# A graph kernel: relation edges parted by source tile, and ten tiles of the second hop summed beside the gathers

## The chip, the cores and the metric

One core of one Trainium2 chip runs the whole program. The metric is the device time of one execution in microseconds (us); several executions are timed, and one more is profiled.

## The reference

A graph of N = 3125 nodes with D = 256 features and E = 53,125 directed edges (25,000 pairs both ways and 3125 self loops), sorted by destination. Four layers follow each other, each as `x = x + layer(relu(layernorm(x)))`: a weighted neighbour sum with two dense products (sage), two graph convolutions (gcn), two hops of a normalised propagation, and two relational layers:

```python
def hops(x, W, b):                     # h starts as x; norm = dinv[src]*w*dinv[dst]
    h = x
    for _ in range(2):
        h = 0.5 * segment_sum(norm[:, None] * h[src], dst, N) + 0.5 * x
    return relu(h) @ W.T + b

def rgcn_layer(x, W, b, src, dst, edge_type):      # W: 8 x 256 x 256
    xt = einsum('ni,rio->rno', x, W)
    msg = relu(xt[edge_type, src] + b)
    return segment_sum(msg, dst, N)

h = relu(layernorm(x)); x = x + hops(h, W, b)
h = relu(layernorm(x)); x = x + rgcn_layer(rgcn_layer(h, W0, b0, ...), W1, b1, ...)
```

All data are fp32. Edge types (0 to 7), sources and destinations are drawn evenly.

## The kernel before

The nodes lie in 25 tiles of 128. The stages run in order: sorting edges into blocks and building the dense 3200 x 3200 weight and count matrices in DRAM beside the sage layer; `gcn1`, `gcn2`, `hop1`, `hop2` as dense sums; and four relation passes `rel1a`, `rel1b`, `rel2a`, `rel2b`. All engines' programs are written out by hand and meet through semaphores.

**The dense stages.** For each destination tile SyncE loads a row of 25 blocks (832 and 768 KB) into one of two places of `stream`, and PE multiplies each with the 25 tiles of the table (L992) into `agg`. In `hop2` each tile then goes through a chain: VectorE makes the rows in `post` (`hop2_rows`), PE turns them (`hop2_turn`), multiplies them with the hop weight (`rows_product`), VectorE adds to x and norms (`hop2_product`, with a root on ScalarE), PE turns the normed rows (`turn_normed`), ScalarE keeps them turned in `h_sb` (`copy_normed`), and PE makes relation products from them (`relations`, L870). The stage's order is that of `static_tiles`: a list of parts, each with a lag in tiles.

**Relation products and tables.** `y = rows @ W[r]` is made for pairs of relations (a 512-wide PSUM bank each), VectorE adds the bias into `y_sb` (L1510), ScalarE applies relu in place (L1182) and issues the store of 256 KB to a table in DRAM with a row per relation and node. Each of `hop2`, `rel1a`, `rel1b`, `rel2a` makes two pairs (four relations) for all 25 tiles: `hop2` relations 0 to 3 of layer 1, `rel1a` relations 4 to 7 of layer 1 with a lead of three tiles (`AHEAD`), `rel1b` relations 0 to 3 of layer 2 once a tile's layer-1 rows are ready, `rel2a` relations 4 to 7 of layer 2.

**The edges of the passes.** Beside `gcn1` the edges are parted: those with relation below `EARLY` = 4 come first, the others behind them from the next group of 512 on, both in order of destination. `rel1a` and `rel2a` go over the early edges, `rel1b` and `rel2b` over the late ones. The list has 420 chunks of 128 edges, 105 quads of four chunks, 210 pairs. The inputs give 52 early quads (208 gathers) and 53 late ones (212). GpSimd issues one indirect DMA per chunk (L767), which fetches 128 table rows of 1 KB into a ring of 32 chunks, `gathered`. Before a quad it waits for `table_ok`, which ScalarE raises once all stores that the half needs have landed (`allow`), and for `ring_free`. SyncE waits for landed quads in order and raises `pair_landed`.

**A visit.** For each destination tile PE and VectorE load the tile's first and last pair from `key_bounds` into registers (L431, L432), and go over its pairs (`over_pairs`): one visit, then a loop of four at a time, then up to three under conditions (L492 to L497). VectorE makes the one-hot of a pair (L1903), at most a few visits ahead of PE; PE multiplies one-hot and gathered rows for both chunks (L1097, two instructions per fp32 product, four per visit) into `agg`. A pair at a tile bound is visited twice. After a tile VectorE takes the sum out: `rel1a` to `t_sb` (L1880), `rel1b` adds the first half and writes the layer's rows (L1883), `rel2a` and `rel2b` add to x (L1885).

**The order of tiles in a pass** comes from `over_tiles`: per turn the parts (each a lag and a function), then the tile's visits. The first and last turns, in which some part is missing, are written out; the middle is a loop of two tiles. SyncE loads the weights of layer 2 for relations 0 to 3 behind `hop2`, ScalarE those for 4 to 7 behind its part of `rel1a`.

## Time and profile before

| | us |
|---|---|
| median of 3 runs | 4099.6 |
| lowest and highest run | 4083.5, 4114.0 |
| profiled execution | 4084.7 |
| its span, first to last instruction | 4082.9 |
| mean granted TensorE clock | 0.796 |

The profile is of one execution. Busy time counts an engine's data work; registers, branches and waits are not in it. "Issue" is idle time for which the profile shows no release. An engine whose name ends in q or ldq (DVEq, PEldq) is its sequencer: the scalar instructions between the data work. A releaser is inferred from the last semaphore event, so with a wait for several of them the name can be the wrong one. Stage bounds used below are 2248.6 us (first sum of `hop2`), 2640.1 (its last product), 3024.6, 3343.9 and 3702.6 (the last tile sums taken out of `rel1a`, `rel1b`, `rel2a`).

### The profile page before, as it was taken

What the parts mean: (1) busy time and instruction counts of PE and PEld (TensorE: products, weight loads), DVE (VectorE), ACT (ScalarE), POOL (GpSimd) and SP (SyncE); (2) the same over time, 40 slices, a digit from 0 to 9 for tenths busy, and PEclk for the clock granted to TensorE, in tenths of its full rate; (3) what the DMA queues carried; (4) which work ended last, traced back from release to release, by engine and by line L of the source; (5) the groups of instructions that cost most, each with busy time, mean ns of one, the idle gap of its engine ahead of it and who ended that gap; (6) DMA issues with size and microseconds to landing.
All of it is one profiled execution on the core that took longest, in us unless ns stands there. A gap on an engine that the chain in (4) does not pass through costs nothing.

```text
span 4082.9 us, 41847 instructions
## 1 busy us (share of the span) xinstructions
PE 2549.8 (62%) x11183; PEld 1820.8 (45%) x11184; DVE 1327.9 (33%) x2819; ACT 595.1 (15%) x1783; POOL 1638.6 (40%) x1701
## 2 busy tenths in 40 slices
PE   3202019999974111119999999957747786774445
PEld 2101018999962000006788777634434443443333
DVE  2201027888863000006311254323223332232112
ACT  0000015666630000000000011111101121110000
POOL 6675760000005777750000000056556636665553
PEclk7556559999987555559999999978878897887777
DMA  2000002222232000006875444344434434442232
GB/s 74 2 2 2 2 14 99 112 112 112 115 108 73 13 13 13 10 20 184 293 271 171 143 135 146 112 117 121 121 101 123 124 110 120 122 123 87 84 89 62
DMA packets 208108, 393.36 MB, mean 96 GB/s; under 512 B 52672, under 2 KB 141870, under 8 KB 207818
## 3 DMA queue, kind: packets, MB, share of 16 engines
q1 hardware_dynamic: 56004, 196.11, 14.2%
q0 software_dynamic: 66944, 111.48, 10.4%
q10 hardware_dynamic: 84998, 83.76, 6.0%
q8 instruction: 83, 1.36, 0.1%
q14 instruction: 79, 0.65, 0.1%
HBM read 244.89 MB, written 146.32 MB: 96 GB/s over the span
## 4 chain that ended last, share of the span: by engine, by line
PE 46%; issue 27%; another core or an unknown queue 10%; DVE 7%; DVEq 5%; POOL 2%; ACT 1%; DMA 1%; PEldq 1%; PEld 0%; SPq 0%; ACTq 0%; POOLq 0%
PE agg L992 13%; PE agg L1097 8%; PE y L870 7%; PE agg L934 6%; PE agg L988 4%; PE y L911 4%; POOL gathered L767 2%; PE prod L855 2%; DVEq L1903 1%; DVE onehot L1903 1%; PE y L914 1%; DVEq L432 1%; DMA gathered<-table_rel,idx_rel 1%; DVEq L431 1%
## 5 line engine op out<-in xcount | busy, mean ns | idle before, releaser
L767 POOL DMA_INDIRECT gathered<-table_rel,idx_rel x840 | 805.3, 959 | 1442.6 <-ACTq L1338 909.7
L1097 PE MATMUL agg<-gathered,onehot 128*128 x2072 | 625.1, 450 | 412.9 <-issue 272.5
L1097 PEld LDWEIGHTS agg<-gathered,onehot 128*128 128x128 f32 x2072 | 434.1, 222 | 605.1 <-issue 548.7
L1903 DVE SCALAR_TENSOR_TENSOR onehot<-iota,keybase,edges 128x256 f32<-128x256 f32 x518 | 240.3, 484 | 827.8 <-issue 333.1
L751 POOL DMA_INDIRECT edges_parted<-parted,pos_u x416 | 425.0, 1022 | 184.2 <-issue 131.1
L712 POOL DMA_INDIRECT edges_bucketed<-edges,pos_u x416 | 401.3, 965 | 205.9 <-issue 125.6
L988 PE MATMUL agg<-gathered,stream 128*128 128x384 bf16 x625 | 163.9, 389 | 495.7 <-issue 477.9
L870 PE MATMUL y<-rel_sb,turned 128*128 128x512 f32 x600 | 305.3, 657 | 91.4 <-issue 62.6
L934 PE MATMUL agg<-h_sb,stream 128*128 128x257 f32 x1250 | 338.3, 395 | 6.8 <-ACT t_sb L1242 6.8
L988 PEld LDWEIGHTS agg<-gathered,stream 128*128 128x128 bf16 x625 | 65.0, 106 | 594.1 <-issue 565.1
L911 PE MATMUL y<-gathered,rel_sb 128*128 128x128 f32 x1300 | 238.9, 293 | 63.1 <-ACT t_sb L1242 39.7
L992 PE MATMUL agg<-t_sb,stream 128*128 128x256 f32 x1250 | 273.7, 379 | 0.0
L992 PE MATMUL agg<-gathered,stream 128*128 128x256 f32 x1250 | 271.0, 380 | 0.0
L911 PEld LDWEIGHTS y<-gathered,rel_sb 128*128 128x128 f32 x1300 | 221.3, 195 | 88.2 <-ACT t_sb L1242 26.4
L992 PEld LDWEIGHTS agg<-gathered,stream 128*128 128x128 f32 x1250 | 238.4, 191 | 32.7
L992 PEld LDWEIGHTS agg<-t_sb,stream 128*128 128x128 f32 x1250 | 237.5, 190 | 32.3
L817 PE MATMUL y<-carry,ident 128*128 128x425 f32 x50 | 34.3, 777 | 321.0 <-issue 246.7
L740 POOL IOTA gathered<- 128x416 f32 x1 | 0.5, 482 | 583.7 <-issue 583.7
L870 PEld LDWEIGHTS y<-rel_sb,turned 128*128 128x128 f32 x600 | 119.4, 209 | 251.8 <-issue 210.9
L934 PEld LDWEIGHTS agg<-h_sb,stream 128*128 128x128 f32 x1250 | 216.9, 193 | 28.8 <-issue 7.1
L1182 ACT ACTIVATE rel_sb<-rel_sb 128x512 f32<-128x512 f32 x200 | 125.7, 629 | 705.5 <-DVE rel_sb L1510 583.5
L1224 ACT ACTIVATE gathered<-gathered,recs 128x128 f32<-128x128 f32 x650 | 208.9, 391 | 37.4 <-DVE gathered L1557 35.0
(211 smaller groups left out, 2415.2 us busy)
## 6 DMA issues: line engine op xcount, KB each, us to landing
table_rel<-rel_sb ACTq DMA_DIRECT2D x200, 256.0 KB
stream<-weights_dense SPq DMA_DIRECT2D x50, 832.0 KB
stream<-weights_dense SPq DMA_DIRECT2D x50, 768.0 KB
table_rel<-zeros ACTq DMA_DIRECT2D x2, 12800.0 KB, 82.5
weights_dense<-stream SPq DMA_DIRECT2D x25, 832.0 KB, 3.4
stream<-counts_dense SPq DMA_DIRECT2D x50, 416.0 KB
weights_dense<-stream SPq DMA_DIRECT2D x25, 768.0 KB, 3.2
stream<-counts_dense SPq DMA_DIRECT2D x50, 384.0 KB
```

What stands on the lines that cost most here:

```text
L712: pool.indirect_dma_start(recs_dram, bass.IndirectOffsetOnAxis(ap=pos_u[0:rows, c:c + 1], axis=0), edges[0:rows, c, :], None).then_inc(s_s ...
L751: pool.indirect_dma_start(parted_dram, bass.IndirectOffsetOnAxis(ap=pos_u[:, c:c + 1], axis=0), parted[:, c, :], None).then_inc(s_scat[q % ...
L767: pool.indirect_dma_start(gathered[:, slot * D:(slot + 1) * D], None, tables[n], bass.IndirectOffsetOnAxis(ap=idx_rel[:, c:c + 1], axis=0) ...
L870: mm = pe.matmul(to[:], rows[:, k, :], relw[:, k, 2 * g:2 * g + 2, :], start=(k == 0), stop=(k == KB - 1))
L911: pe.matmul(bank[:, k * D:k * D + P], src_hot[:, h % 2, bucket, :], pair_hot[:, h % 2, bucket, 0, :], start=j == 0, stop=j == len(buckets) ...
L934: mm = pe.matmul(sums("sage", t)[:, 0:D + 1], stream[:, t % 2, s * P:(s + 1) * P], table("sage", s), start=s == 0, stop=s == TILES - 1, sk ...
L988: mm = pe.matmul(sums(n, t)[:, 0:3 * HID], half_counts(at, part)[:, place], pieces[n][:, s, :, :].rearrange("p k d -> p (k d)"), start=s = ...
L992: mm = pe.matmul(sums(n, t)[:, 0:width], half(at, part)[:, place], table(n, s), start=s == 0, stop=s == TILES - 1)
L1097: mm = pe.matmul(agg[b][:, 0:D], onehot[:, place * 2 + k, :], gathered[:, bass.ds(((p + pairs0) & (GP - 1)) * (2 * D) + k * D, D)], start= ...
L1182: nc.scalar.activation(pair, pair, ACT.Relu).then_inc(y_in_sbuf, 1)
L1224: ins = nc.scalar.activation(pair_hot[:, h % 2, j, 0, :], pair_hot[:, h % 2, j, 1, :], ACT.Copy, scale=recs[:, t % RECS, columns[j], 2:3])
L1903: nc.vector.scalar_tensor_tensor(onehot[:, place * 2:place * 2 + 2, :], iota[:].unsqueeze(1).broadcast_to([P, 2, P]), keybase[:, bass.ds(t ...
```

## The change

`EARLY` is now a number of source tiles, 15. An edge is early when its source node lies in the first 15 tiles, whatever its relation. The table of a layer is ready for the early edges when 15 tiles have the products of all eight relations.

- `hop2` runs for tiles 0 to 14 only, with four pairs of products per tile (`PAIRS`). Each pair has one place in `y_sb` and one PSUM bank.
- The tiles 15 to 24 of `hop2` run inside `rel1a`, as a step per two destination tiles (`STEPS`, 13 steps, `hop2_step` on PE and VectorE, a loop over `STEPS` on ScalarE): the dense sum of tile s, turn and product of s-1, norm of s-2, relation products of s-3. They have one place of `stream` for the blocks, and ScalarE issues the loads (`load_late_blocks`) once the sum before has used it. The relation products take two banks in turn, because the sums take the other two.
- `rel1a` is written out whole on PE and VectorE (`unrolled=True`). Its sums go to `rel_sums`, a part of `stream`, since `t_sb` still holds the hop's table.
- `rel1b` makes four pairs for tiles 0 to 14 and keeps the turned rows of 15 to 24; ScalarE allows the early gathers of layer 2 once tile 14 is stored, inside this pass. `rel2a` makes four pairs for tiles 15 to 24, again three tiles ahead.
- ScalarE loads all of layer 2's weights behind its steps of `rel1a`; PE waits for them, and for the last bias add, ahead of `rel1b`.
- `over_tiles` gives every part its own range of tiles and loops over each run of at least four turns that are alike.
- Sixteen zero fills of 10 tiles take the place of two of 100; the ten key comparisons go two per tile to tiles 7 to 11; several small tensors share the space of `stream`; the padding edges get the last node as source.

The diff, cut to its core:

```diff
-    EARLY = REL // 2
+    EARLY = 15
+    STEPS = range(EARLY, TILES + 3)
...
+        def step_at(i):
+            return STEPS[(i + 1) // 2] if (i + 1) % 2 == 0 and (i + 1) // 2 < len(STEPS) else None
...
+            i = turns.start
+            while i < turns.stop:
+                alike = 1
+                while i + alike < turns.stop and has(i + alike) == has(i):
+                    alike += 1
+                if alike >= 4 and not unrolled:
+                    with eng.Fori(0, alike // 2) as j:
+                        for k in range(2):
+                            turn(lambda lag, k=k: j * 2 + (i + k - lag), i + k)
+                    i += alike // 2 * 2
+                else:
+                    turn(lambda lag: i - lag, i)
+                    i += 1
...
-        PRODUCTS = {"hop2": (0, 0), "rel1a": (1, 0), "rel1b": (0, 1), "rel2a": (1, 1)}
+        PRODUCTS = {"hop2": (0, range(TILES)), "rel1b": (1, range(EARLY)), "rel2a": (1, range(EARLY, TILES))}
+        PAIRS = REL // 2
...
+        def pair_bank(n, t, j):
+            return y_ps[j % 2 if few_banks(n, t) else j]
...
+        def load_late_blocks(eng, t):
+            for part in range(2):
+                eng.wait_ge((half_free, sum_ready)[part], TILES * (DENSE.index("hop2") + 1) + t)
+                eng.dma_start(half(0, part), dense(w_dram, t, part)).then_inc(s_stream[0][part], 16)
...
-                for j in range(2):
-                    g = 2 * late + j
-                    to, _ = relation_pair(n, bank, j)
-                    pe.wait_ge(y_added, pairs_until(n, t) + (j + 1))
+                for j in range(PAIRS):
+                    pe.wait_ge(y_added, tiles_until(n, t) * PAIRS + (j + (3 if few_banks(n, t) else 1)))
                     for k in range(KB):
...
+            def hop2_step(s):
+                if s is None:
+                    return
+                if late_tile(s - 3):
+                    hop2_relations(s - 3, (s - 3) % 2)
+                if late_tile(s - 1):
+                    hop2_turn(s - 1, (s - 1) % 2)
+                if s == EARLY:
+                    pe.wait_ge(y_added, PAIRS * EARLY + 4)
+                if late_tile(s):
+                    dense_visits("hop2")(s)
+                if late_tile(s - 2):
+                    turn_normed("hop2", s - 2, (s - 2) % 2)
+                if late_tile(s - 1):
+                    rows_product("hop2", s - 1, columns(hopw_t))
...
-                     "rel1a": [(-AHEAD, lambda t, b: relations("rel1a", t, b))],
-                     "rel1b": [(2, lambda t, b: relations("rel1b", t, b)), (1, rel1b_turn)],
-                     "rel2a": [(-AHEAD, lambda t, b: relations("rel2a", t, b))],
+                     "rel1a": [(-1, lambda t, b: hop2_step(step_at(t - 1)), range(TILES))],
+                     "rel1b": [(2, lambda t, b: relations("rel1b", t, b), PRODUCTS["rel1b"][1]), (1, rel1b_turn, range(TILES))],
+                     "rel2a": [(-AHEAD, lambda t, b: relations("rel2a", t, b), range(TILES - EARLY))],
...
-            allow("hop2", 0, late)
-            over_tiles(act, None, parts["rel1a"], 0)
-            load_relations(act, rel_w1, EARLY, REL, s_wrel[2])
-            allow("rel1a", late, RQ)
+            allow(EARLY, 0, late)
+            for s in STEPS:
+                if late_tile(s - 3):
+                    finish_relations("hop2", s - 3, 0)
+                if late_tile(s - 1):
+                    copy_turned("hop2", KB, s - 1)
+                if late_tile(s - 2):
+                    root("hop2", s - 2)
+                if late_tile(s) and late_tile(s + 1):
+                    load_late_blocks(act, s + 1)
+                if late_tile(s - 2):
+                    copy_normed("hop2", s - 2)
+            load_relations(act, rel_w1, 0, REL, s_wrel[1])
+            allow(TILES, late, RQ)
             over_tiles(act, None, parts["rel1b"], 0)
-            allow("rel1b", 0, late)
             over_tiles(act, None, parts["rel2a"], 0)
-            allow("rel2a", late, RQ)
+            allow(2 * TILES, late, RQ)
...
-                nc.vector.tensor_scalar(early, edges[:, :, 3], float(EARLY), None, ALU.is_lt).then_inc(s_early, 1)
+                nc.vector.tensor_scalar(early, edges[:, :, 0], float(EARLY * P), None, ALU.is_lt).then_inc(s_early, 1)
```

## Rows read from the trace of the kernel before

**Rows 1.** The page: busy time of each engine (share of the span).
```profile
PE 2549.8 (62%) x11183; PEld 1820.8 (45%) x11184; DVE 1327.9 (33%) x2819; ACT 595.1 (15%) x1783; POOL 1638.6 (40%) x1701
```

**Rows 2.** Busy time in five stretches: hop2, rel1a, rel1b, rel2a, rel2b.
```profile
core 0: us, PE busy (x) PEld busy (x) DVE busy (x) ACT busy (x) POOL busy (x), PEclk, DMA share, GB/s
2248.60:2640.10 391.50, 388.89 (x1651) 303.10 (x1651) 153.44 (x327) 51.55 (x124) 0.00 (x0) 1.00 0.41 132
2640.10:3024.60 384.50, 251.20 (x714) 142.98 (x712) 100.25 (x203) 42.47 (x77) 225.53 (x236) 0.82 0.41 122
3024.60:3343.90 319.30, 242.17 (x756) 147.20 (x756) 99.20 (x202) 43.03 (x92) 175.70 (x185) 0.88 0.39 112
3343.90:3702.60 358.70, 254.36 (x722) 146.38 (x722) 103.01 (x207) 45.95 (x84) 207.04 (x216) 0.85 0.40 120
3702.60:4082.90 380.30, 178.11 (x532) 123.21 (x532) 72.29 (x158) 0.00 (x0) 197.01 (x205) 0.71 0.28 80
```

**Rows 3.** Timeline of POOL, start and length, at two places: steady issue, rel2a's first gather.
```profile
3312.48 0.95 POOL L767 DMA_INDIRECT gathered<-table_rel,idx_rel  x1 [0.30 <-issue]
3313.73 0.95 POOL L767 DMA_INDIRECT gathered<-table_rel,idx_rel  x1 [0.30 <-issue]
...
3356.11 0.95 POOL L767 DMA_INDIRECT gathered<-table_rel,idx_rel  x1 [41.43 <-ACTq L1338]
```

**Rows 4.** Waits from 2640 to 4083: total us, times, longest us.
```profile
POOL gathered L767 <- PE agg L1097: 246.5, 107, 10.4
PE agg L1097 <- issue: 272.5, 134, 16.2
PE agg L1097 <- DVE onehot L1903: 116.7, 29, 13.3
PE agg L1097 <- SPq L667: 21.3, 14, 9.3
```

**Rows 5.** Timeline of PE near rel1b's end: product, turn, five visits, next product.
```profile
3312.70 3.69 PE L870 MATMUL y<-rel_sb,turned 128*128 128x512 f32 x8 [0.36 <-issue]
3316.23 0.38 PE L840 MATMUL turn_ps<-ident,post 128*128 128x128 f32 x2
3316.45 4.48 PE L1097 MATMUL agg<-gathered,onehot 128*128 x20
3321.70 3.70 PE L870 MATMUL y<-rel_sb,turned 128*128 128x512 f32 x8 [0.77 <-issue]
```

**Rows 6.** Single lines: a tile's sum taken out (rel1a, rel1b, rel2a and rel2b).
```profile
L1880 DVE COPY t_sb<-agg x25: 411/414/425, 2701.3 to 3024.6; 128x256 f32 x18, 128x256 f32<-128x256 f32 x7
L1883 DVE TENSOR_TENSOR post<-agg,t_sb x25: 411/414/425, 3048.1 to 3343.9; 128x256 f32<-128x256 f32 x25
L1885 DVE TENSOR_TENSOR x_sb<-agg,x_sb x50: 411/424/425, 3411.7 to 4077.9; 128x256 f32 x40, 128x256 f32<-128x256 f32 x10
...
3716.80 0.42 DVE L1885 TENSOR_TENSOR x_sb<-agg,x_sb 128x256 f32<-128x256 f32 x1 [13.73 <-remote]
```

**Rows 7.** rel2b: VectorE's timeline, its scalar line L431; then the latter in rel1b.
```profile
3833.75 2.00 DVE L1903 SCALAR_TENSOR_TENSOR onehot<-iota,keybase,edges 128x256 f32<-128x256 f32 x4 [11.13 <-remote]
...
L431 DVEq SEQ_ASSERT  x1: 717/717/717, 3829.2 to 3829.2; - x1
...
L431 DVEq SEQ_ASSERT  x18: 23/23/23, 3103.2 to 3321.7; - x18
```

**Rows 8.** Timeline of PE, first tiles of rel1a and rel1b.
```profile
2647.20 13.18 PE L870 MATMUL y<-rel_sb,turned 128*128 128x512 f32 x24 [6.50 <-ACT turned L1163]
...
2691.21 6.50 PE L870 MATMUL y<-rel_sb,turned 128*128 128x512 f32 x8 [9.56 <-issue]
...
3016.22 1.19 PE L1097 MATMUL agg<-gathered,onehot 128*128 x2 [7.92 <-issue]
```

**Rows 9.** Groups of PE's instructions in hop2: busy us, mean ns of one.
```profile
L992 PE MATMUL agg<-t_sb,stream 128*128 128x256 f32 x1250 | 273.7, 379 | 0.0
L870 PE MATMUL y<-rel_sb,h_sb 128*128 128x512 f32 x199 | 89.7, 593 | 0.5 <-ACT h_sb L1155 0.5
L855 PE MATMUL prod<-hopw_t,turned 128*128 128x256 f32 x100 | 25.8, 381 | 0.5 <-ACT turned L1148 0.5
L850 PE MATMUL turn_ps<-ident,normed 128*128 128x128 f32 x50 | 9.6, 274 | 1.7 <-DVEq L1811 1.7
```

**Rows 10.** DMA issues: a load of 1024 KB of relation weights, us to landing.
```profile
rel_sb<-in_L_gnn_W SPq DMA_DIRECT2D x2, 1024.0 KB, 8.4
```

More of the change, by code:

```diff
@@ L439, in behind @@
                 for lag, part in parts:
-                    if 0 <= i - lag < TILES:
+                    if 0 <= i - lag < tiles:
                         part(i - lag, (i - lag) % 2)
-            for i in range(TILES):
+            for i in range(tiles):
                 if visits:
@@ L447, in static_tiles @@
             for back, part in ending or ():
[L448 to L449 removed]
+                part(tiles - back, (tiles - back) % 2)
+            for i in range(tiles, tiles + most if ending is None else 0):
                 behind(i)
[L452 to L477 removed]
@@ new lines, in step_at, with late_tile, over_tiles, has @@
+        def step_at(i):
+            return STEPS[(i + 1) // 2] if (i + 1) % 2 == 0 and (i + 1) // 2 < len(STEPS) else None
+        def late_tile(t):
+            return EARLY <= t < TILES
+        def over_tiles(eng, visits, parts, first_key, after=(), unrolled=False):
+            all_parts = (*parts, *after)
+            turns = range(min([lag + tiles.start for lag, _, tiles in all_parts] + [-1]),
+                          max([lag + tiles.stop for lag, _, tiles in all_parts] + [TILES - 1]))
+            def has(i):
+                return (visits is not None and 0 <= i + 1 < TILES, *(i - lag in tiles for lag, _, tiles in all_parts))
+            def turn(tile, i):
+                mine = has(i)
+                for (lag, part, _), now in zip(parts, mine[1:]):
+                    if now:
+                        part(tile(lag), (i - lag) % 2)
+                if mine[0]:
+                    t = tile(-1)
+                    visits(t, (i + 1) % 2, bounds_of(eng, t + first_key, key_bounds))
+                for (lag, part, _), now in zip(after, mine[1 + len(parts):]):
+                    if now:
+                        part(tile(lag), (i - lag) % 2)
+            i = turns.start
[11 more added lines that the diff above has]
+                    i += 1
@@ L619, in stream_blocks @@
             def stream_blocks(n, of, to):
-                for t in range(TILES):
+                for t in range(EARLY if n == "hop2" else TILES):
                     at = TILES * (DENSE.index(n) + 1) + t
@@ L987, in visits @@
                             if split:
-                                mm = pe.matmul(sums(n, t)[:, 0:3 * HID], half_counts(at, part)[:, place],
+                                mm = pe.matmul(sums(n, t)[:, 0:3 * HID], half_counts(where, part)[:, place],
                                                pieces[n][:, s, :, :].rearrange("p k d -> p (k d)"),
@@ L991, in visits @@
                             else:
-                                mm = pe.matmul(sums(n, t)[:, 0:width], half(at, part)[:, place], table(n, s),
+                                mm = pe.matmul(sums(n, t)[:, 0:width], half(where, part)[:, place], table(n, s),
                                                start=s == 0, stop=s == TILES - 1)
@@ L1085, in _ @@
                     pe.sem_inc(S[n, "normed_turned"], 2)
-                static_tiles(dense_visits(n), parts[n])
+                static_tiles(dense_visits(n), parts[n], tiles=EARLY if n == "hop2" else TILES)
             def visits_of(n):
```

217 lines of the change are left out of this document (112 added, 105 removed).

## The prediction

> **What bounds the kernel now.** I read the page first, then the busy time by stage, then the waits of POOL and PE, then single tiles. The page gives PE 62% of the span [rows 1], but this is a mean over stages with different limits. The stages that the change touches [rows 2] are hop2 (391.5 us), and the four relation passes, which I call P1 to P4 (rel1a 384.5, rel1b 319.3, rel2a 358.7, rel2b 380.3). In hop2 PE is busy 388.9 of 391.5 us at clock 1.00: it is bound by matmuls, and each removed matmul there is time. In P1 to P4 PE is busy 251, 242, 254 and 178 us, at clocks of 0.82, 0.88, 0.85 and 0.71. So 77 to 202 us of each pass are PE idle, and the question is whether work of hop2 fits in there.
>
> The gathers do not set the pace. POOL issues one in 0.95 us plus 0.30 before the next, 1.25 us in all [rows 3]; 840 of them need 1050 of the 1443 us of the four passes. POOL waited 246.5 us for PE to free ring slots [rows 4], and PE waited for landed pairs only 21.3 us. The ring is full and its consumers, PE and VectorE, are late. What are they late with? A tile of five visits costs PE 4.48 us, and its product 3.69 us, when POOL has nothing more to issue [rows 5]: a tile in 9 us. With POOL busy, P2's mean tile is (3343.9-3048.1)/24 = 12.3 us, P1's 13.5, P3's 12.1 and P4's 15.0 [rows 6]. The difference is in the sequencers. In P4 VectorE stands 11.1 us ahead of a tile's first one-hot, and the scalar instructions of that stretch take 0.7 us each, where the same line takes 0.02 us in P2's loop [rows 7]. The same happens to PE in the first tiles of a pass, which are written out and not looped: 9.56 and 7.92 us of "issue" [rows 8]. Code just reached, while POOL issues, is slow; a loop that is warm is not, apart from P4's.
>
> **hop2.** Ten tiles leave: 10 x 391.5/25 = 156.6 us. Fifteen tiles get products for all eight relations: one fp32 instruction takes 89.7/199 = 0.45 us [rows 9], eight more per tile are 3.6 us, 54 us together. New length 289, so **-102.5 us**. The rest of what hop2 gets is hidden by PE's 19 us per tile: two key comparisons per tile on VectorE, two more bias adds, stores of 1 MB per tile.
>
> **P1, the ten tiles beside the gathers.** One late tile costs PE its 25 blocks, 273.7/25 = 10.95 us; 16 product instructions, 7.2; hop product, 25.8/25 = 1.03; two turns, about 0.8 [rows 9]: 20.0 us at full clock, every second tile. The adds with two PSUM banks are paced by PE's 1.8 us per pair. The block load waits on ACT for the sum before it, with the copy of the normed rows queued behind; the next step is two tiles (over 40 us) away, which covers both. Removed: 25 products of 3.7 us.
>
> Now the sum. The start, 2640.1 to 2701.3, is 61.2 us, less three products (13.2) [rows 8] = 48; the first dense tile lies in its shadow. Then 24 tiles. Today they take 323.3 us, 81 of them the 22 other products, so 10.1 us remain per tile, for 5.2 visits: 1.96 us a visit. Fifteen of 25 source tiles hold 1920/3125 = 61.4% of the edges: 32,600, or 64 quads of 512, 256 gathers, 128 pairs and 24 repeats at tile bounds = 152 visits, 6.2 per tile. At today's rate this is 12.1 us per tile. But the pass is now written out on PE and VectorE, so that every tile is new code. Bounds: from below 6 us (0.9 us a visit as in [rows 5]), from above P4's rate, 2.85 us a visit [rows 6], 17.6. I take **13.5**, nearer to the loop than to P4, since half of the tiles follow a dense step in which VectorE can catch up. P1 = 48 + 24 x 13.5 + (200 - 11) = 561, **+176.5 us** (bounds: 48 + 144 + 189 = 381 and 661). POOL needs 320 us and is no floor.
>
> **P2.** Its gathers now need the products of tile 24, made just ahead of P1's last tile. The start is like P1's, 48 us less some 6 for that tile's visits: 42 in place of 23.5. The 2 MB of weights (1 MB landed in 8.4 us [rows 10]) land in this gap. Then 4.2 visits per tile at P2's (12.3-3.8)/5.2 = 1.64 us = 6.9, times 24 = 165; 15 products of 7.4 = 111; and some 20 for nine tiles that lose their product and so may fall to P4's rate (in full 9 x 4.2 x 1.2 = 45, so half). 338 us, **+19**.
>
> **P3.** Its gathers may start when tile 14's products are stored, some six tiles before P2 ends, so POOL's 41.4 us wait [rows 3] goes. The start of 67.8 us becomes three products (22) and 8: 30. Seven tiles keep products of 7.4 us beside visits of 10.5 (1.70 a visit): 126. Seventeen have visits alone. POOL sets their floor, 10.2 gathers x 1.25 = 12.8 us; P4's rate sets the ceiling, 17.6. I take 15.5: 264. Together 420, **+61** (+15 to +97).
>
> **P4.** Today's form, 4.3 visits per tile in place of 5.2: 24 x 12.2 = 294, start 8, end 5 = 307, **-73** (at P3's present rate and with POOL's floor 217, so -163).
>
> Sum: -102.5 + 176.5 + 19 + 61 - 73 = +81 us on the profiled execution's 4084.7 (span 4082.9 and 1.8 around it): **4166 us**. The median of the three runs, 4099.6, is 15 above the profiled one; I let the number stand on the profiled one. Everything else (aliases in SBUF, sixteen zero fills for two, padding edges in the late part) lies beside dense stages bound by PE and costs nothing.
>
> **A rule that speaks for the change.** The rows say that written-out tiles at the start of a pass stall for 8 to 10 us [rows 8]. The Trainium skill (Runtime: NRT & Kernel Launch, section Instruction fetch mechanics) says that a taken branch breaks the sequential prefetch and that kernels prefer full unrolling. By that rule P1 would lose its loop stalls and run its visits at P2's 1.64 us, and the sum would be 4086 us in place of 4166; the trace does not bear it out, since the tiles with 9.56 and 7.92 us of stall are written out [rows 8].
>
> **Rivals.**
> - *The idle time takes the ten tiles (faster).* The 133 us of PE idle in P1 [rows 2] are waits that a train of 66 matmuls covers, since VectorE and POOL run ahead meanwhile. P1 = 410, +25; with the other terms -70: **4014 us**. It decides at one number: P1's rest per tile. At 10.1 us, what it is today, P1 is 479 and the sum is zero; below 8.4 the kernel is over 1% faster. For it: [rows 5] show 9 us tiles. Against it: these have POOL silent, and P1 has 256 gathers.
> - *Moved, not won (no change).* P1's visits run at 1.64 us in written-out code as in P2's loop: 244 + 237 = 481, +96.5, others as above: **4086 us**. Or they keep 1.96 (+143.5) and P3's bare tiles run at POOL's floor (+15): 4087. The unrolling rule of the Trainium skill (Runtime: NRT & Kernel Launch) would end here.
> - *All new code at P4's rate (much slower).* P1 661 (+276), P3's seventeen tiles at 17.6 (+97): **4301 us**. For it: P4 and the first tiles. Against it: the last tiles of each pass are written out too and don't stall, though POOL is silent there.
>
> **Chances.** The forecast 0.38, the much slower 0.11, no change 0.24, faster 0.27. The range that leaves out no more than 2 in 10 reaches from the middle of the faster case to near the slowest: 4015 to 4285. The forecast's own range is 4110 to 4230, from 11.5 to 16 us per tile of P1. About 1%, 41 us, is what a measurement here can tell from no change. Faster by over 1%: 0.27; within 1%: 0.24; slower: 0.49.
>
> **What would show it.** hop2 about 289 us with PE full: the first term. P1 near 561 us with POOL idle over 200 us and scalar instructions of 0.7 us on PE and VectorE between tiles: the second; if P1 is below 480, the rival has it. POOL without a wait for ACT between P2 and P3: the third. P3 longer than today with bare tiles of 15 us; P4 near 307. The prediction fails first on P1's rest per tile, where 1 us is 24 us of time, and next on P3 and P4, whose bare loops could be warm after all.

## The result, and the profile after

The changed kernel takes 4190.4 us (median of 10 runs, 4186.8 to 4199.7) against 4101.5 for the kernel before (10 runs beside it): ratio 1.022, 95% interval 1.020 to 1.024. It is slower, as forecast; 4166 was said, and the range of 4015 to 4285 holds it. The profiled execution took 4192.9 us (span 4191.1), against 4084.7 before.

The page of the changed kernel: busy time by engine. Then its busy time in the five stretches hop2, rel1a, rel1b, rel2a and rel2b (P1 to P4), which answer to [rows 2]; columns as there.

```profile
PE 2585.8 (62%) x11183; PEld 1851.1 (44%) x11184; DVE 1333.0 (32%) x2819; ACT 573.0 (14%) x1718; POOL 1638.1 (39%) x1701
```

```profile
2251.00:2539.80 288.80, 285.37 (x1111) 204.56 (x1109) 126.64 (x238) 49.88 (x104) 0.00 (x0) 1.00 0.42 137
2539.80:3135.30 595.50, 388.83 (x1348) 267.72 (x1348) 141.87 (x317) 36.11 (x71) 247.10 (x259) 0.81 0.34 102
3135.30:3473.40 338.10, 243.24 (x716) 142.36 (x716) 98.70 (x193) 45.24 (x83) 181.16 (x190) 0.84 0.42 124
3473.40:3912.60 439.20, 284.72 (x770) 175.88 (x770) 105.88 (x218) 29.69 (x52) 243.59 (x254) 0.75 0.34 100
3912.60:4191.10 278.50, 153.45 (x428) 105.78 (x428) 60.74 (x133) 0.00 (x0) 132.80 (x139) 0.73 0.27 78
```

| stage | before | forecast | after |
|---|---|---|---|
| hop2 | 391.5 | 289 | 288.8 |
| P1 | 384.5 | 561 | 595.5 |
| P2 | 319.3 | 338 | 338.1 |
| P3 | 372.9 | 420 | 439.2 |
| P4 | 366.1 | 307 | 278.5 |

The column before has P3 and P4 with another bound than [rows 2]. The bound of 3702.6 us used there is the 24th of `rel2a`'s 25 sums; the 25th is the one at 3716.80 in [rows 6], and `rel2b`'s first comes 35 us behind it:

```profile
3751.67 0.42 DVE L1885 TENSOR_TENSOR x_sb<-agg,x_sb 128x256 f32<-128x256 f32 x1 [6.33 <-issue]
```

The busy time of the kernel before in P3 and P4 by the right bound:

```profile
3343.90:3716.80 372.90, 258.48 (x730) 148.64 (x730) 103.44 (x209) 45.95 (x84) 217.90 (x227) 0.84 0.40 119
3716.80:4082.90 366.10, 173.99 (x524) 120.96 (x524) 71.86 (x157) 0.00 (x0) 186.16 (x194) 0.71 0.28 79
```

hop2 gives its 102.7 us. The passes together go from 1442.8 to 1651.3 us. TensorE's work in them grows by 144.4 us (the sum of its busy times, 925.8 to 1070.2, the matmuls at lower clocks among it), and its idle time grows too, from 517.0 to 581.1 us. So there were 517 us of TensorE idle in the passes before, and as a sum they took up none of the moved work. The experiments ask why.

The waits of the changed kernel in the four passes, which answer to [rows 4] (total us, times, longest us):

```profile
POOL gathered L817 <- PE agg L1165: 482.6, 107, 23.8
PE agg L1165 <- issue: 342.1, 132, 26.1
PE agg L1165 <- DVE onehot L1982: 148.0, 50, 22.3
PE agg L1165 <- SPq L716: 19.5, 7, 8.8
```

GpSimd waits twice as long for ring slots (482.6 us for 246.5), TensorE still hardly ever for rows (19.5 us), and "issue", time for which the profile shows no release, is its largest wait. A place in P1 shows what lies there. The timeline of the changed kernel, one tile and the step behind it (start, length, engine, line, operation, idle time before):

```profile
2772.27 0.94 POOL L817 DMA_INDIRECT gathered<-table_rel,idx_rel  x1 [19.15 <-PE agg L1165]
...
2786.58 2.04 PE L1165 MATMUL agg<-gathered,onehot 128*128 x4 [2.86 <-issue]
...
2791.21 0.95 POOL L817 DMA_INDIRECT gathered<-table_rel,idx_rel  x1 [0.30 <-issue]
2793.06 0.49 DVE L1982 SCALAR_TENSOR_TENSOR onehot<-iota,keybase,edges 128x256 f32<-128x256 f32 x1 [12.36 <-remote]
...
2795.50 2.07 PE L1165 MATMUL agg<-gathered,onehot 128*128 x4 [6.88 <-issue]
...
2797.83 7.85 PE L920 MATMUL y<-rel_sb,h_sb 128*128 128x512 f32 x16 [0.26 <-issue]
...
2819.82 0.95 POOL L817 DMA_INDIRECT gathered<-table_rel,idx_rel  x1 [19.20 <-PE agg L1165]
```

And the register instructions of VectorE's and TensorE's sequencers between 2784 and 2795 (count, then shortest, median and longest in ns):

```profile
L537 DVEq ALU_OP  x2: 700/700/701, 2784.4 to 2785.8; - x2
L537 DVEq COMPARE_BRANCH  x3: 4/697/697, 2786.5 to 2794.2; - x3
L1980 DVEq ALU_OP  x2: 691/696/700, 2787.2 to 2788.6; - x2
L1163 PEldq ALU_OP  x1: 690/690/690, 2785.8 to 2785.8; - x1
```

From 2772.3 GpSimd issues 16 gathers, one each 1.25 us. At 2778.6 the register instructions of both sequencers become slow: they end on a common beat of 0.70 us. The line for a one-hot's address takes 0.045 us as its median over a whole run. At 2794.9, under 3 us after GpSimd's last gather of that row, they are fast again. I call such a stretch a **spell**. Note that GpSimd then stands still while TensorE does its step. GpSimd's issue and TensorE's work take turns.

Spells can be counted. I take every register instruction (ALU_OP, FUSED_REGOPS, COMPARE_BRANCH, SEQ_ASSERT, MOVE) of TensorE, VectorE or ScalarE of 0.67 to 0.745 us, join those under 2.5 us apart, and sum the stretches. The kernel before has 545 us of spells in 78 stretches (by pass 154, 104, 133, 154), the changed kernel 562 in 57 (170, 126, 186, 80). Of TensorE's 517 us of idle time in the passes before, 311 lie inside spells and 206 outside; of the changed kernel's 581, 323 inside and 258 outside. In the kernel before, sorted by rows of gathers without a break of 1 us: 15 rows of up to four have next to none (under 0.1 us each); 41 rows of five to eight have 4.4 us each, begun 6.4 us (median) after the row's start; 18 rows of nine to twelve have 8.2 us; 12 longer ones 17.9 us. So a spell starts some 6 to 7 us into a row (median; single ones 3 to 15 us) and goes on until about 2 us behind it. This table was made after the first four runs, and is where the second theory below comes from.

### The profile page after: what moved, and what is told of

It reads as the page before. It is cut to its first block, busy times and chain, and to the rows that moved or that the text cites. A ratio compares the mean times of both kernels' runs of the same rounds, so it can differ in the third digit from the quotient of the medians.

```text
span 4191.1 us, 41486 instructions
## 1 busy us (share of the span) xinstructions
PE 2585.8 (62%) x11183; PEld 1851.1 (44%) x11184; DVE 1333.0 (32%) x2819; ACT 573.0 (14%) x1718; POOL 1638.1 (39%) x1701
## 3 DMA queue, kind: packets, MB, share of 16 engines
q1 hardware_dynamic: 52356, 180.31, 12.7%
## 4 chain that ended last, share of the span: by engine, by line
PE 46%; another core or an unknown queue 26%; issue 13%; DVE 7%; DVEq 4%; POOL 1%; ACT 1%; DMA 1%; PEldq 0%; SPq 0%; PEld 0%; ACTq 0%; POOLq 0%
PE agg L1043 10%; PE agg L1165 10%; PE y L920 8%; PE agg L984 6%; PE y L961 3%; PE y L1043 3%; POOL gathered L817 1%; PE prod L905 1%; PE agg L1039 1%; DVE onehot L1982 1%; DVEq L1982 1%; DVEq L1980 1%; PE y L964 1%; ACT gathered L1294 1%
## 5 line engine op out<-in xcount | busy, mean ns | idle before, releaser
L1165 PE MATMUL agg<-gathered,onehot 128*128 x2072 | 678.8, 483 | 528.8 <-issue 342.1
L1165 PEld LDWEIGHTS agg<-gathered,onehot 128*128 128x128 f32 x2072 | 468.8, 240 | 730.5 <-issue 661.6
L801 POOL DMA_INDIRECT edges_parted<-stream x416 | 426.0, 1024 | 180.9 <-issue 129.5
L762 POOL DMA_INDIRECT edges_bucketed<-edges,stream x416 | 400.5, 963 | 186.8 <-issue 125.9
L1294 ACT ACTIVATE gathered<-gathered,stream 128x128 f32<-128x128 f32 x650 | 208.9, 391 | 38.2 <-DVE gathered L1636 30.8
L867 PE MATMUL y<-carry,ident 128*128 128x425 f32 x50 | 33.2, 754 | 271.4 <-issue 193.6
L920 PE MATMUL y<-rel_sb,h_sb 128*128 128x512 f32 x400 | 188.4, 626 | 18.8 <-issue 18.4
L1216 ACT COPY turned<-turn_ps 128x512 f32<-128x512 f32 (+2 forms) x75 | 30.9, 412 | 1235.6 <-PE turn_ps L890 1188.9
L1818 DVE TENSOR_TENSOR post<-agg,t_sb 128x128 f32<-128x128 f32 x50 | 14.6, 291 | 570.0 <-remote 545.6
L920 PE MATMUL y<-rel_sb,turned 128*128 128x512 f32 x400 | 180.1, 604 | 12.2 <-issue 7.6
```

What stands on the lines that cost most here:

```text
L762: pool.indirect_dma_start(recs_dram, bass.IndirectOffsetOnAxis(ap=pos_u[0:rows, c:c + 1], axis=0), edges[0:rows, c, :], None).then_inc(s_s ...
L801: pool.indirect_dma_start(parted_dram, bass.IndirectOffsetOnAxis(ap=pos_u[:, c:c + 1], axis=0), parted[:, c, :], None).then_inc(s_scat[q % ...
L920: mm = pe.matmul(pair_bank(n, t, j)[:], rows[:, k, :], relw[:, k, 2 * j:2 * j + 2, :], start=(k == 0), stop=(k == KB - 1))
L1165: mm = pe.matmul(agg[b][:, 0:D], onehot[:, place * 2 + k, :], gathered[:, bass.ds(((p + pairs0) & (GP - 1)) * (2 * D) + k * D, D)], start= ...
L1294: ins = nc.scalar.activation(pair_hot[:, h % 2, j, 0, :], pair_hot[:, h % 2, j, 1, :], ACT.Copy, scale=recs[:, t % RECS, columns[j], 2:3])
```

## The experiments

Names that begin with b are made from the kernel before, with a from the changed one. "Before" is timed again beside each. The column of spells is the profiled run's, by the count above.

| run | us (median) | ratio to before, 95% | spells, us |
|---|---|---|---|
| b_unroll | 4111.0 | 0.999 to 1.003 | 578 |
| b_unroll_all | 4091.9 | 0.994 to 0.998 | 520 |
| b_quarter | 3598.3 | 0.873 to 0.881 | 27 |
| a_hop25 | 4202.4 | 1.021 to 1.028 | 515 |
| b_narrow | 4094.2 | 0.996 to 0.999 | 555 |
| b_reuse | 4089.3 | 0.996 to 0.999 | 459 |
| b_pace1 | 4132.4 | 1.005 to 1.011 | 548 |
| b_short | 4152.9 | 1.007 to 1.018 | 608 |
| b_pace8 | 3986.5 | 0.966 to 0.975 | 165 |
| b_pace4 | 3979.6 | 0.968 to 0.972 | 3 |
| a_pace4 | 3876.7 | 0.939 to 0.948 | 19 |
| a_mid | 3881.5 | 0.943 to 0.952 | 18 |

**b_unroll: is written-out code slow?** The edit, with the same flag at VectorE's call:

```diff
-                over_tiles(pe, visits_of(n), parts[n], TILES * (PASSES.index(n) % 2))
+                over_tiles(pe, visits_of(n), parts[n], TILES * (PASSES.index(n) % 2), unrolled=n == "rel1a")
...
+            if unrolled:
+                start = end = TILES
...
+            if unrolled:
+                for i in range(end, TILES + max(lags)):
+                    turn(lambda lag, i=i: i - lag, i % 2, i)
+                return
```

> The kernel before with one change: in the first relation pass (rel1a) the tiles of TensorE and VectorE are written out one after another in place of a loop of two. Theory on record (newly reached code runs its scalar instructions at about 0.7 us each while GpSimd issues gathers): the pass goes from 384.5 us to 440 to 510 us, in the mean 465 (24 tiles by 3.4 us), the other three passes unchanged within 5 us; total 4150 to 4210 us. Rival (a taken branch at each loop turn costs, straight code is as good or better): the pass stays at 384 or falls to 365 to 384 us, total 4080 to 4100 us.

P1's 24 tiles behind the first took 315.3 us (2700.3 to 3015.6, the ends of its first and last sum) where the kernel before has 323.3. The theory on record wanted some 80 us more. It falls. The whole pass took 376.6 us, as the rival said, while the total lies 11 us above the rival's 4080 to 4100: no gain either.

**b_unroll_all: all four passes written out** (`unrolled=True` in both calls).

> The kernel before with the tiles of all four relation passes written out on TensorE and VectorE. Theory on record: rel1a, rel1b and rel2a each lose 50 to 110 us, rel2b (which already ran slowly in before's trace) within 20 us of its 380; total 4250 to 4400 us. Rival of straight code: all four passes the same or a few us faster, total 4040 to 4110 us.

The largest loss was 20 us, in P3 (393.2 for 372.9, from last sum to last sum), and the whole is 0.4% faster. Written-out code is not the reason for the changed kernel's slow P1, nor for anything else here. The rule of the Trainium skill that spoke for the change (Runtime: NRT & Kernel Launch, section Instruction fetch mechanics) has its sign right for all four passes together (0.4%) and shows nothing for P1 alone. What the rule speaks of is a branch whose target lies outside the instructions already fetched. The trace has a DMA queue named instruction; in the passes of the kernel before it moved 39 packets, in b_unroll_all 118, and the kernel that fetched three times as often is the faster one. Fetching is not what makes these sequencers slow.

**b_quarter: GpSimd nearly silent.**

```diff
-                    for k in range(QUAD):
+                    for k in range(QUAD if u < GQ else 1):
...
-                sp.wait_ge(s_scat[u % GQ], (u // GQ + 2 * ROUNDS + 1) * 16 * QUAD)
+                sp.wait_ge(s_scat[u % GQ], (2 * ROUNDS + 1) * 16 * QUAD + u // GQ * 16)
```

> The kernel before with three of four gathers of each quad left out after the first 8 quads of the run (TensorE multiplies the same number of rows, most of them stale). So GpSimd issues a quarter of the gathers and the queue moves a quarter of their bytes; TensorE's and VectorE's programs are the same. Theory on record (TensorE and VectorE run slowly because GpSimd issues beside them): passes fall from 1442.8 us together to 1000 to 1200, total 3650 to 3860 us, with tiles at about 9 us where no product stands in them. Rival A (the pace of the passes is TensorE's and VectorE's own, whatever GpSimd does): the passes keep 1400 to 1440 us, total 4050 to 4100. Rival B (rows arrive too late for the visits, 1.25 us a gather): also falls to about 3650 to 3860, but then TensorE's sequencer times per scalar instruction are the same as before (0.02 to 0.7 us in the same places), while the theory says that they become short everywhere.

3598 us, 52 below the range given; the passes took 952.9 us where it has 1000 to 1200, and P1's tiles 8.6 us with their products, (2907.1 - 2701.9)/24. Waits of TensorE and GpSimd in its passes, by total; then its busy time in P1 to P4:

```profile
POOL gathered L767 <- PE agg L1097: 580.9, 175, 8.3
PE agg L1097 <- DVE onehot L1903: 61.3, 23, 4.5
PE agg L1097 <- issue: 19.3, 18, 7.5
PE agg L1097 <- SPq L667: 14.1, 6, 2.8
```

```profile
2639.00:2907.10 268.10, 219.10 (x720) 138.95 (x718) 100.46 (x205) 43.41 (x79) 79.32 (x83) 0.91 0.33 102
2907.10:3135.20 228.10, 208.57 (x757) 137.09 (x758) 97.29 (x203) 43.46 (x93) 44.35 (x46) 0.99 0.25 77
3135.20:3379.70 244.50, 216.96 (x730) 138.27 (x728) 101.58 (x208) 45.51 (x83) 56.01 (x59) 0.97 0.29 92
3379.70:3591.90 212.20, 146.24 (x524) 110.03 (x524) 70.74 (x156) 0.00 (x0) 45.48 (x46) 0.90 0.15 44
```

"Issue" falls from 272.5 [rows 4] to 19.3 us. The passes shrink by 1442.8 - 952.9 = 489.9 us, and the spells by 518. Of the 489.9, 355 are idle time of TensorE (517 to 162) and 135 its busy time, with its granted clock at 0.90 to 0.99 in place of 0.71 to 0.88. TensorE and VectorE, with the same programs, loops and written-out tiles, run without spells when GpSimd issues little (the 27 us that are left lie almost all in the first row of 32 gathers, which this kernel still has). That rejects rival A, and also B, since the register instructions did become short. So in the larger part of its 517 us TensorE was not waiting for data: it was slowed.

**a_hop25: the changed kernel without steps.**

```diff
+    HOP = TILES
-    STEPS = range(EARLY, TILES + 3)
+    STEPS = range(HOP, TILES + 3)
...
-                     "rel1a": [(-1, lambda t, b: hop2_step(step_at(t - 1)), range(TILES))],
+                     "rel1a": [],
```

(and `HOP` for `EARLY` wherever the second hop's own split is meant, and `rel1a` without `unrolled`, so a loop again).

> The changed kernel with the second hop summed for all 25 tiles before the passes, as in the kernel before; so no steps in rel1a, which is a loop of bare visits again; edges stay parted 15 to 10 by source tile. Hop2 grows from 288.8 to 470 to 490 us (25 tiles by 19.25, each with all four pairs of relation products). Theory on record: rel1a, bare and looped, runs as the changed kernel's rel2a does in its bare tiles (17 us) or faster, 350 to 440 us in place of 595.5; rel1b, rel2a, rel2b as in the changed kernel (338, 439, 278); total 4120 to 4220 us. Rival (the steps lay in idle time and cost nothing, the rest of rel1a is the price of 60% of the edges in one pass): rel1a stays above 480 us and the total is above 4260 us.

Its hop2 took 478.0 us, P1 447.8, then 296.6, 428.6 and 277.3. P1 is bare visits in a loop, and has 203 us of spells, more than the P1 with steps. It is just above the range of the theory on record (350 to 440) and well below the rival's 480; the total is inside the first's range. So the steps did cost P1 time, 147.7 us between the two, but the share of 61% of the edges costs time too: 16.1 us per bare tile, (3176.8 - 2790.0)/24, in a warm loop. Warm loops are not spared. Of the two ways to use the 15 to 10 split, neither gains: 4202 and 4190 us.

**b_narrow: an eighth of the bytes, the same number of gathers.**

```diff
-                            gathered[:, slot * D:(slot + 1) * D], None, tables[n],
+                            gathered[:, slot * D:slot * D + (D if u < GQ else 32)], None,
+                            tables[n] if u < GQ else tables[n].rearrange("r (a b) -> (r a) b", b=32),
```

> The kernel before with gathers of 32 of 256 columns after the first 8 quads (output is not the reference's: TensorE multiplies mostly stale columns): GpSimd issues the same number of gathers of 128 rows, the queue moves an eighth of their bytes. If the spells come of GpSimd's issue (descriptors), they stay at 400 us or more and the total is 4020 to 4110 us. If they come of the bytes on the DMA engines, spells fall under 100 us and the total is 3580 to 3750 as with a quarter of the gathers.

4094 us and 555 us of spells, as with all bytes. Between 2640 and 3590 us the gathers' DMA queue moved 13.0 MB in place of 74.8, and the time of its packets fell from 28.5% to 8.8% of the 16 DMA engines' span. So the bytes play no part, nor does how busy the DMA engines are with them. What is left is the issue on GpSimd; the number of packets (18,645 for 27,373) fell much less than the bytes and was not tested apart from it.

**b_reuse: fewer register instructions.**

```diff
-                    visits(t, (bank + 1) % 2, bounds_of(eng, t + first_key, key_bounds))
+                        if not edge:
+                            edge.append(eng.value_load(key_bounds[BOUNDS:P, first_key:first_key + 1], min_val=0, max_val=RP - 1))
+                        edge.append(eng.value_load(key_bounds[BOUNDS:P, t + first_key + 1:t + first_key + 2], min_val=0, max_val=RP - 1))
+                        visits(t, (bank + 1) % 2, (edge.pop(0), edge[0]))
```

> The kernel before with all four passes written out on TensorE and VectorE and, at each tile, one bound loaded in place of two (the last bound of a tile is kept as the first of the next), at a constant address. About 8 register instructions fewer per tile and engine. Spell theory: those that fell into a spell cost 0.7 us each; with 40% of the passes in spells some 2 us a tile, so 100 to 200 us less than the 4092 us with both bounds loaded if a shorter program means shorter spells; but the spells' lengths are set by GpSimd's rows of gathers, so part of it comes back: 4000 to 4080 us. The theory on record (newly reached code) expects about the same. If register instructions are not what is slow: 4085 to 4100, no change.

4089 against 4092 with both bounds loaded: no gain that these runs can tell. It is outside the 4000 to 4080 expected of the spell theory and inside the 4085 to 4100 of the rival, that register instructions are not what is slow. The trace speaks against that rival (0.70 us each in spells), but this run does not. The profiled run has 459 us of spells for 520, but it was also the shortest of its eleven (4064 us). I read it so: fewer slow instructions don't shorten a spell whose ends GpSimd's row sets. That is argued, not shown.

**b_pace4: never more than four gathers in a row.** The theory now: the spells come of rows of gathers; break the rows and they are gone.

```diff
+                    for i in range(2):
+                        nc.gpsimd.iota(pause[:, 0:416], pattern=[[1, 416]], base=0, channel_multiplier=1,
+                                       allow_small_or_imprecise_dtypes=True).then_inc(paused, 1)
+                        pool.wait_ge(paused, u * 2 + i + 2)
```

> The kernel before with two small GpSimd operations (an iota of 416 columns, each waited for) behind each quad of gathers, so that GpSimd never issues more than four gathers in a row. The theory formed on the first four runs (spell theory): when GpSimd issues gathers back to back, TensorE's and VectorE's sequencers fall, from about 6.4 us after the row of gathers began until about 2 us after it ended, to one register instruction per 0.70 us; rows of four gathers (5 us) have no spell. It expects nearly no spell (under 100 us in all, where the kernel before has 545 us), the four passes paced by GpSimd at about 6.6 us a quad (5.0 issue, 1.6 pause; 210 quads 1390 us) or faster by TensorE, total 3950 to 4080 us. If spells depend on the mean rate of gathers alone and a pause of 1.6 us does not empty what fills up, spells stay above 300 us and the total is 4120 to 4400.

3979.6 us, 3% faster than the kernel before, by making GpSimd do more. A quad and its pause in the timeline of POOL; then the waits in the passes; then the busy time of P1 to P4:

```profile
2804.38 0.95 POOL L769 DMA_INDIRECT gathered<-table_rel,idx_rel  x1 [0.27 <-POOL pause L774]
...
2808.14 0.94 POOL L769 DMA_INDIRECT gathered<-table_rel,idx_rel  x1 [0.30 <-issue]
2809.09 1.05 POOL L774 IOTA pause<- 128x416 f32 x2
2810.41 0.98 POOL L769 DMA_INDIRECT gathered<-table_rel,idx_rel  x1 [0.27 <-POOL pause L774]
```

```profile
PE agg L1103 <- SPq L669: 180.1, 72, 4.9
PE agg L1103 <- issue: 117.9, 59, 4.5
```

```profile
2639.00:2969.60 330.60, 245.11 (x715) 146.70 (x713) 99.67 (x204) 42.75 (x77) 255.37 (x318) 0.87 0.44 132
2969.60:3301.50 331.90, 250.23 (x757) 154.42 (x758) 97.90 (x202) 43.39 (x93) 251.78 (x313) 0.86 0.40 118
3301.50:3639.90 338.40, 251.57 (x730) 150.67 (x728) 101.73 (x207) 45.47 (x83) 255.18 (x318) 0.87 0.42 126
3639.90:3967.40 327.50, 192.61 (x524) 136.16 (x524) 71.06 (x156) 0.00 (x0) 252.46 (x313) 0.73 0.33 94
```

3 us of spells are left. The bound has changed hands: all passes are now equally long whatever TensorE has in them, TensorE waits 180 us for landed rows (21.3 before), GpSimd has no wait for ring slots left (246.5 us before), and 210 quads by 6.1 us are 1281 of the 1328 us.

**b_short, b_pace1, b_pace8: which pause?** One operation behind a quad; a tiny one behind each gather; four behind every second quad.

> The kernel before with one small GpSimd operation behind each quad in place of two: pause about 0.8 us in place of 1.3, 5.5 us a quad. Spell theory, if what fills up is emptied by any pause of this size: no spells, passes 210 by 5.5 = 1155 to 1250 us, total 3880 to 3940. If 0.8 us is too short, spells return (200 us or more) and the total is 3990 to 4110.

> The kernel before with one very small GpSimd operation (an iota of 16 columns, waited for) behind each gather: the gathers come every 1.55 to 1.7 us in place of 1.25, evenly. If what counts is how densely gathers follow each other, the spells (545 us in the kernel before) fall under 200 us and the total is 3950 to 4080 us. If what counts is only that GpSimd is not idle for over 6.4 us, spells stay (400 us or more) and, with 840 gathers at 1.6 us = 1340 us of issue and longer rows of it, the total is 4200 to 4500.

> The kernel before with four small GpSimd operations behind every second quad: the same mean rate of gathers as with two behind each, but rows of eight. If the length of a row without pause decides, each row of eight (10 us) has a spell of 4 to 6 us again (105 rows, 400 us or more in all) and the total is 4000 to 4150. If the mean rate decides, no spells and 3970 to 4000 us as with two behind each quad.

The gap between a quad and the next was 1.3 us in b_pace4, and in b_short only 0.8:

```profile
2822.32 1.09 POOL L769 DMA_INDIRECT gathered<-table_rel,idx_rel  x1 [0.30 <-issue]
2823.40 0.50 POOL L774 IOTA pause<- 128x416 f32 x1
2824.18 0.95 POOL L769 DMA_INDIRECT gathered<-table_rel,idx_rel  x1 [0.27 <-issue]
```

With 0.8 us the spells are all back (608 us) and the pause is a pure loss. With a gather each 1.39 us, evenly (b_pace1, from 2799.11 to 2800.50), they are back too (548). With 2.4 us behind each eight they come in part: 165 us, 7.9 us (median) into a row, and the time, 3986 us, is hardly above b_pace4's: inside the range given for the mean rate, though not without spells. So neither "a row of eight has its spell" nor "any break empties it" held. What fits all, as a picture and not as something seen: something fills while gathers come each 1.25 to 1.39 us and empties in pauses; at 1.53 us a gather on average, in rows of four, it does not reach the point. In b_short and b_pace1 the spells came back, and the times missed the ranges given for that (43 us above 4110, 68 us below 4200). That a bound on the mean lies between 1.39 and 1.53 us is read from these runs, not foreseen, and b_pace8 (about 1.53 us a gather too, 165 us of spells) shows that the mean alone does not decide.

**a_pace4: the change with no spells.** The same pause in the changed kernel.

> The changed kernel with the pause of the kernel before's best variant (two small GpSimd operations behind each quad of gathers, rows of at most four gathers). Spell theory: the changed kernel lost because TensorE's own work and the spells (562 us of them) add up in the passes, and ten tiles of the second hop were added to that sum; without spells the passes are paced by GpSimd (210 quads by 6.1 us = 1285 us), the ten tiles lie beside that, and the move is then worth most of the 102 us it takes out of hop2: total 3870 to 3950 us, faster than the kernel before with the same pause (3980 us). If the ten tiles cost their time whatever GpSimd does: 4060 to 4180 us.

3876.7 us: 5.6% faster than the kernel before (0.939 to 0.948), and 102.9 us under b_pace4 (3979.6), or 109.7 under b_pace8, which ran on the same chip beside it. That is what hop2 gives, 102.7. The stretches hop2 and P1 to P4:

```profile
2251.00:2540.00 289.00, 285.53 (x1113) 204.70 (x1112) 126.81 (x238) 50.52 (x105) 0.18 (x1) 1.00 0.42 136
2540.00:2963.20 423.20, 360.50 (x1331) 260.14 (x1329) 141.49 (x313) 35.59 (x70) 311.67 (x387) 0.92 0.47 144
2963.20:3229.80 266.60, 223.89 (x716) 138.04 (x716) 99.63 (x192) 45.53 (x84) 209.37 (x260) 0.94 0.50 147
3229.80:3612.20 382.40, 268.72 (x770) 172.90 (x770) 104.43 (x218) 29.33 (x51) 301.33 (x374) 0.83 0.39 113
3612.20:3870.20 258.00, 155.26 (x428) 108.67 (x428) 60.57 (x132) 0.00 (x0) 195.15 (x242) 0.75 0.33 95
```

The four passes take 1330.2 us, b_pace4's 1328.4, though TensorE is busy for 1008.4 us in them in place of 939.5. Its idle time, 388.9 us in b_pace4, falls to 321.8. For the four passes as a sum this is the rival "the idle time takes the ten tiles", once nothing slows the sequencers. It is the fastest of all kernels here but for b_quarter, which leaves gathers out.

**a_mid: a smaller pause still?** The second operation with 208 columns.

> The changed kernel with the second of the two small GpSimd operations behind each quad halved (208 columns in place of 416): about 5.8 us a quad, 1.46 us a gather, between the 1.53 us a gather without spells and the 1.39 us a gather with over 500 us of them. Spell theory with a bound on the mean rate: if the bound lies below 1.46, no spells and the passes are shorter by 210 by 0.25 = 50 us: 3820 to 3840 us; if it lies above, spells return (200 us or more) and the total is 3950 to 4150 us. I give the first 0.4.

Not decided. Four gathers and pause took 6.0 us (2799.30 to 2805.29), where a_pace4 has 6.0 to 6.2 (2799.10 to 2805.13, 2805.13 to 2811.18): the smaller operation ended sooner, but the next gather began 0.41 us behind it in place of 0.27. So the 1.46 us a gather that I wanted was never run. 18 us of spells and 3881.5 us (3867 to 3895) are a_pace4's.

## Why the prediction was right, and where it was not

**hop2, -102.5.** 288.8 us at clock 1.00. Right, and in a_pace4 the same (289.0).

**The whole.** +81 us were forecast and the profiled span grew by 108. As lengths, two stages were forecast too short (P1 by 34 us, P3 by 19) and one too long (P4 by 28), so part of the nearness of 4166 to 4190 is errors that cancel. The range of 4015 to 4285 also held the no-change case, 4086. Direction and size are right; the mechanism behind the largest term is not.

**P1, +176.5; measured +211.0.** The rest per tile was the number to be tested, and its size was right: the 24 tiles behind the first sum took 3135.3 - 2607.7 = 527.6 us; less nine dense blocks of 11.1 (9 x 11.1 = 100), products (82.8) and 19.5 for turns and hop products, 325 are left, 13.5 per tile, as forecast. The start was mis-sized: 67.9 us where I had 48. Two stalls lie in it. The timelines of VectorE (first two lines) and TensorE there, which answer to [rows 8]:

```profile
2584.01 0.48 DVE L1982 SCALAR_TENSOR_TENSOR onehot<-iota,keybase,edges 128x256 f32<-128x256 f32 x1 [29.69 <-issue]
2595.26 0.48 DVE L1982 SCALAR_TENSOR_TENSOR onehot<-iota,keybase,edges 128x256 f32<-128x256 f32 x1 [10.77 <-remote]
...
2584.86 2.07 PE L1165 MATMUL agg<-gathered,onehot 128*128 x4 [22.30 <-DVE onehot L1982]
2601.95 7.16 PE L1165 MATMUL agg<-gathered,onehot 128*128 x24 [15.01 <-DVE onehot L1982]
```

In the 29.7 us VectorE's sequencer has no instruction at all from 2554.7 to 2583.8, which is not the beat of 0.7 us. In a_pace4 the same code's start takes 33.2 us (2540.0 to 2573.2), so this stall too seems to go with the density of gathers (one profile of each). TensorE's last visit before it ended at 2562.6 us, so at least 21 us of it are no wait for TensorE, and the instruction queue moved nothing from 2546 to 2586 us; what it is stays open. The other 14 us of P1's miss are the steps' own work: 202 us of TensorE behind the first sum where the sum had 189, most of it in the relation products (82.8 for 72).

**The reason I gave for 13.5 was wrong.** I wrote: code just reached, while POOL issues, is slow; a loop that is warm is not, apart from P4's. Half of it stands. The slowness is register instructions at 0.7 us, on TensorE and VectorE at once, and it goes with GpSimd's issue (b_quarter). But whether code is new or looped does not matter (b_unroll, b_unroll_all, a_hop25's P1). I took the first tiles of a pass for slow because they are new; they are where GpSimd fills an empty ring, 28 to 36 gathers in one row. And P4 for an odd pass; its rows of gathers are of 12 to 16 where P2's are of 8. That 13.5 came out right is luck in good part: I had placed it between two measured rates, which were one with short spells and one with long ones, for a reason that has nothing to do with either. The upper of the two was also misread, as follows.

**P4's rate.** I took 15.0 us per tile for P4 from the sum at 3716.80 [rows 6] as if it were `rel2b`'s first. It is `rel2a`'s last, so 15.0 holds the 34.9 us of P4's start, which the forecast then added once more. The right rates are (4077.9 - 3751.7)/24 = 13.6 us for P4 and (3716.8 - 3411.7)/24 = 12.7 for P3 (12.1 in the prediction). P4's rate of 2.85 us a visit becomes 2.6, and the ceiling of 17.6 us per tile for P1 and P3 becomes 16.

**P2, +19; P3, +61; P4, -73.** By the right bound the kernel before has 372.9 and 366.1 us in P3 and P4, and measured are +18.8, +66.3 and -87.6. As lengths, which the forecast gave too: P2 338.1 for 338, P3 439.2 for 420, P4 278.5 for 307. P2's is luck: its start took 48.9 us for 42 and its tiles 289.2 for 296. P3's miss is its start, 44.2 us for my 30: four tiles' products (30.2 us) stand before the first sum, where I had counted three. Behind it the six tiles with products took 17.9 us each, as forecast, and the eighteen bare ones 16.0 for my 15.5. P4's tiles took (4186.1 - 3924.2)/24 = 10.9 us for my 12.2, which rests on the misread 15.0. The wait of 41.4 us for ScalarE before rel2a's gathers [rows 3] is gone, as said; the waits list 3.6 us for that line.

```profile
POOL gathered L817 <- ACTq L1413: 3.6, 1, 3.6
```

**Moved, not won**, 4086 us, asked for visits of 1.64 us in written-out code. Fell: the rest per tile was 13.5, and in b_unroll's written-out P1 it was (315.3 - 81)/24 = 9.8 us for 5.2 visits, 1.9 us a visit. **The idle time takes the ten tiles**, 4014 us, fell for the kernel as changed, and its failure has a clear ground: idle time that a neighbour's activity makes is no room. The work goes where GpSimd is silent, and GpSimd then makes up its gathers in one row of 16 to 20 with a spell of 16 to 21 us. The spells add up to about the same whether TensorE has work between the rows of gathers or not: 170 us of spells in P1 for 154, and 138 us of work on top (111 for the dense blocks, 20 for turns and hop products, 37 more for the visits, 27 less for relation products; the parts overlap a little). Spells do not explain all of P1: its TensorE idle rose by 73 us, 30 of them inside spells and 20 in the start outside them. The remaining 23 were not traced. Of the much slower case, 4301 us, P3's ceiling came near (16.0 by the right rate), P1's did not. In all, the step of the prediction that failed is the one from slow sequencers to newly reached code.

## What to carry to other kernels

Idle time of an engine is room for more work only if you know what it is idle for: "issue" with no releaser, next to a neighbour that never pauses, may be slowness and not a wait. Look at the length of single register instructions before you plan to fill such a gap, and test by thinning out the suspected neighbour. Where the engine whose issue goes with the trouble is not the bound, pacing it can be worth more than moving work: here 3% alone, and it turned a move that lost 2.2% into one that brings a further 2.6 points.

## What the runs showed of the hardware

- Indirect gathers of 128 rows issued on GpSimd each 1.25 us (0.95 and 0.30) slow register instructions of TensorE's and VectorE's sequencers from 0.045 us (median of a line) to 0.70 us, on one beat for both, from about 6.4 us (median of rows of five to eight in the kernel before) into the row of gathers until about 2 us behind it. With a quarter of the gathers 27 us of this are left of 545.
- It does not hang on bytes: 32 columns for 256 changed nothing (555 and 545 us of spells). It hangs on density: with a pause of 1.3 us behind four gathers (1.53 us a gather) 3 us of spells, with 0.8 us (1.37 us a gather) 608, and with 2.4 us behind eight 165. A pause just too short costs time for nothing (ratio 1.012).
- What is being filled was not shown. The Trainium skill (DMA: Bandwidth & Descriptors, section SWDGE vs HWDGE vs iDMA) says that GpSimd's cores build a pair of descriptors for each DMA operation in rings in SBUF. That agrees with a cost by gather and not by byte (b_narrow), but no run here shows how it would reach two other sequencers.
- TensorE's granted clock followed: P1 of the changed kernel at 0.81 with spells and 0.92 with 1 us of them, with the same matmuls.
